# Graph attention over 32,768 edges: the last group's aggregate moved between the two halves of the next group's queries on TensorE

## The diff under test

In TensorE's loop over the groups, `aggregate(g - 1)` now stands behind half 0 and ahead of half 1 of `queries(g + 1, ...)`. The orders of the other engines, all buffers and all waits are as they were.

```diff
                 if g + 1 < NG:
                     at = block_of(g + 1)
                     queries(g + 1, 0, at)
-                if g + 1 < NG:
-                    queries(g + 1, 1, at)
                 if g:
                     aggregate(g - 1)
                 if g + 1 < NG:
+                    queries(g + 1, 1, at)
                     shifts(g + 1, at)
             aggregate(NG - 1)
```

## The computation

```python
q = (z @ Wq + bq).reshape(L, H, D)          # L 1024, H 8, D 64
k = (z @ Wk + bk).reshape(L, H, D)
v = (z @ Wv + bv).reshape(L, H, D)
scores = jnp.einsum('ehd,ehd->eh', q[row], k[col]) * scale + bias   # 32768 edges
m = jax.ops.segment_max(scores, row, num_segments=L)
p = jnp.exp(scores - m[row])
ssum = jax.ops.segment_sum(p, row, num_segments=L)
alpha = p / ssum[row]
out = jax.ops.segment_sum(alpha[:, :, None] * v[col], row, num_segments=L)
```

## Where the time went without the edit

| | before |
|---|---|
| time, median of 3 | 1469.97 us |
| the profiled execution's own time | 1476.11 us |
| its span in the profile | 1474.3 us |
| TensorE (PE) matmul busy | 1264.3 us, 86% |
| VectorE (DVE) busy | 1030.6 us, 70% |
| ScalarE (ACT) busy | 718.2 us, 49% |
| GpSimd (POOL) busy | 671.7 us, 46% |
| the chain that ended last, queries (L1332) and aggregate (L1356) | 12% and 16% of the span |

### Its profile

How to read it: one execution, slowest core, us unless ns; L and a number is a source line. 1 busy time by engine, 2 the same in 40 slices (tenths; PEclk the granted TensorE clock), 3 DMA queues, 4 the chain that set the end, 5 groups by cost and what they waited for, 6 DMA issues and landing times.

```text
span 1474.3 us, 20169 instructions
## 1 busy us (share of the span) xinstructions
PE 1264.3 (86%) x4825; PEld 699.2 (47%) x4865; DVE 1030.6 (70%) x1663; ACT 718.2 (49%) x2412; POOL 671.7 (46%) x737
## 2 busy tenths in 40 slices
PE   2699666644477899999999999899999999998997
PEld 1445222211132477777777777644444444444443
DVE  7625799966589999999999999859321145115066
ACT  1204566544455699999999999912100100101010
POOL 2777777777230688878888888400000000000030
PEclk7899899987799899999999999999999999998999
DMA  9712000000030699999999999830101002000001
GB/s 319 238 62 105 7 13 13 7 8 8 8 132 8 227 337 332 352 345 338 347 350 341 343 350 340 286 145 29 57 1 58 0 0 72 0 0 1 0 15 43
DMA packets 92900, 207.78 MB, mean 141 GB/s; under 512 B 28042, under 2 KB 37386, under 8 KB 92554
## 3 DMA queue, kind: packets, MB, share of 16 engines
q0 software_dynamic: 49088, 151.41, 29.0%
q1 hardware_dynamic: 43722, 55.34, 11.8%
HBM read 191.24 MB, written 15.45 MB: 140 GB/s over the span
## 4 chain that ended last, share of the span: by engine, by line
PE 63%; POOL 17%; issue 8%; DVE 6%; DMA 2%; ACT 2%; SPq 1%; DVEq 0%; POOLq 0%; ACTq 0%
POOL records L445 17%; PE ps L1356 16%; PE ps L1332 12%; PE ps L1426 11%; PE ps L1401 4%; PE ps L1441 4%; PE ps L1439 4%; PE ps L1415 4%; PE ps L1390 2%; PE ps L1453 2%; PE ps L1451 2%; DMA records<-PV,row_i 1%; PE ps L1312 1%; PE ps L1193 1%; DVE PV L984 1%
## 5 line engine op out<-in xcount | busy, mean ns | idle before, releaser
L445 POOL DMA_INDIRECT records<-PV,row_i x256 | 266.8, 1042 | 106.7 <-issue 105.1
L505 POOL TENSOR_TENSOR Xw<-Xw,VECw 128x512 f32<-128x512 f32 x8 | 11.4, 1459 | 478.4 <-PE ps L1441 478.4
L1332 PE MATMUL ps<-W,ohT 128*128 x817 | 192.3, 385 | 15.0 <-DVE PR L920 8.9
L466 POOL DMA_INDIRECT KV<-kv_table,dst_i x140 | 136.4, 974 | 76.0 <-PE ps L1315 38.0
L1426 PE MATMUL ps<-CT,Xw 128*128 128x512 f32 x384 | 168.4, 601 | 2.1 <-DVE Xw L804 2.1
L925 DVE TENSOR_REDUCE score<-PR 128x32 f32<-128x2048 f32 x71 | 161.6, 2275 | 0.0
L519 ACT ACTIVATE std<-var_e 128x1 f32<-128x1 f32 (+2 forms) x35 | 7.1, 204 | 253.6 <-DVE var_e L782 253.6
L580 ACT ACTIVATE TR<-iota_c,recs 128x128 bf16<-128x128 int16 x284 | 90.7, 390 | 81.4 <-DMA recs<-records 65.4
L1282 PE MATMUL ps<-W,oh_b 128*128 128x512 bf16 x280 | 71.8, 402 | 68.3 <-DVE W L888 68.3
L1332 PEld LDWEIGHTS ps<-W,ohT 128*128 128x128 bf16 x852 | 82.7, 98 | 97.2 <-issue 18.7
L1426 PEld LDWEIGHTS ps<-CT,Xw 128*128 128x128 f32 x384 | 74.1, 193 | 95.6 <-issue 92.4
(11 more groups left out here) (238 smaller groups left out, 2407.8 us busy)
## 6 DMA issues: line engine op xcount, KB each, us to landing
inv_degree<-codes SPq DMA_DIRECT2D x71, 128.0 KB, 4.5
W<-weights_t SPq DMA_DIRECT2D x6, 1024.0 KB, 6.6
kv_table<-PR SPq DMA_DIRECT2D x8, 516.0 KB, 2.7
Xw<-in_x SPq DMA_DIRECT2D x2, 2048.0 KB, 9.4
records<-PV,row_i POOLq DMA_INDIRECT x256
weights_t<-ACC SPq DMA_DIRECT2D x3, 1024.0 KB, 5.0
weights_t<-KV SPq DMA_DIRECT2D x3, 1024.0 KB, 5.2
KV<-kv_table,dst_i POOLq DMA_INDIRECT x140, 6.0
```

Of the source, the lines that this page charges most:

```text
L445: nc.gpsimd.indirect_dma_start(out=records[:, :], out_offset=bass.IndirectOffsetOnAxis(ap=row_i[:, t:t + 1], axis=0), in_=rec_src[:, t, :] ...
L466: nc.gpsimd.indirect_dma_start(out=kvr[g % NGATHER][:, j, :], out_offset=None, in_=kv_table[:, :], in_offset=bass.IndirectOffsetOnAxis(ap= ...
L1332: last = mm(ps[:, j, :], ohT[:, g % 2, j, :], Qs[:, s, at, :], start=s == 0, stop=s == 2)
```

## Expected

It took a ring between TensorE and VectorE to bound the edge stage: 7.34 us plus two hand-overs, 7.4 us a group against 6.5. Over 70 groups 0.85 x 70 = 60 us, so 1470 + 60 = 1530 us, range 1510 to 1550.

## Timing with the edit

New time over old: 1.0501, so slower.

The changed kernel takes 1543.59 us (median of 4 runs, 1539.82 to 1545.14) against 1469.28 us (4 runs, 1467.32 to 1471.55). The ratio is 1.0501 with a 95% interval of 1.0477 to 1.0526: 5% slower, 74.3 us. Its profiled execution has a span of 1542.1 us, 67.8 us above that of the kernel before. That difference is smaller than 74.3 because the profiled execution of the kernel before, at 1476.11 us, lay 6.8 us above that kernel's median.

What follows compares the result with a forecast made beforehand.

Steps and rivals of the forecast that it cites:

- half 1 of the queries: On TensorE, between aggregate and second products: half of 2.37 us plus the last matmul's tail, 1.35 us a turn.
- three smaller terms: Per turn: aggregate 3.67 us; second products 1.18 and flush to values' end 1.14; two hand-overs raising 7.34 to 7.4 us.
- TensorE and VectorE are both full, so the change can pay only in waits, and there are almost none: Edge stage: 98.14 and 99.49 us busy of 100; TensorE waits only 0.20 us, ahead of some groups' queries.
- The aggregate comes to its wait before the values are made: On TensorE, the aggregate comes 1.2 us sooner against a margin of 0.64 us; alone, half a microsecond once.
- The ring, 7.4 us a turn: Aggregate, half 1 of next queries, second products, flush, values wait in a circle once per group: 7.4 us against 6.5.
- The aggregate's term: On TensorE, the aggregate's part of one turn: 3.67 us.
- Second products, flush and values: On VectorE: second products 1.18 us, half of 2.35, then 1.14 us from the products' end to the values' end.
- The hand-overs: Two passes between TensorE and VectorE in each turn, taking the sum from 7.34 to 7.4 us.
- ScalarE and the gathers hide: In the edge stage, their work needs at most today's 6.5 us a group and fits inside the longer turn.
- The aggregate fills TensorE's 0.20 us of waiting, 1463 us: Rival on TensorE: without a ring, waits fill in about half the groups, 7 us sooner; chance of over 0.3% faster 0.03.
- the prediction's tail: On TensorE, the last matmul's extra time at the end of the queries' half, included in that half's 1.35 us.

## Afterwards

### Why the prediction was right

The prediction was 1530 us in a range of 1510 to 1550, slower with a chance of 0.93. Measured was 1543.59 us, slower by 5%. The mechanism was the one predicted; one term of its sum, half 1 of the queries, was read too short, and three smaller terms were off as well, one of them the other way.

**The cause.** The main cause of the 74 us is a ring of waits between TensorE and VectorE that makes one turn per group of edges: aggregate, half 1 of the next queries (tiles 2 and 3), the products of that half (the second products), flush, values, next aggregate. It takes 7.56 us, where a group took 6.53 us before, with VectorE 99.49 us of 100 busy, and there are 71 groups, so 70 turns. The runs that show it: with flush and values moved ahead of the second products on VectorE, and TensorE's new order kept, the kernel took 1471.55 us, the same as before the change (ratio 1.0008, interval 0.9993 to 1.0022). With values alone moved ahead, the ring closes through flush, for which the aggregate also waits, as it writes over the sums that flush reads; a turn took 7.01 us and the kernel 1504.81 us. With other VectorE work of 0.45 us a group, the making of selectors, moved into the ring, a turn took 8.00 us and the kernel 1572.33 us. The time follows the turn: 0.55 us more of it, from 7.01 to 7.56, cost 38.8 us, near 70 x 0.55 = 38.5; 0.44 us more, to 8.00, cost 28.7 us, near 70 x 0.44 = 31.

**Step by step.**

- *TensorE and VectorE are both full, so the change can pay only in waits, and there are almost none.* This held. With flush and values ahead of the second products, TensorE has the new order and VectorE is still 98.94 us busy of 100; no time was gained.
- *The aggregate comes to its wait before the values are made.* It does: TensorE stands idle 0.97 us ahead of it in each group. But that wait is no cause in itself. With only two of the aggregate's four tiles between the halves, tile 0 still starts 0.11 us behind the values, and the kernel took 1478.05 us, 0.6% above the kernel before.
- *The ring, 7.4 us a turn.* The links were right, the sum was 0.15 us short. The aggregate's term was 3.67 us, its length from start to end; from its start to that of half 1 it measured 3.58, since half 1 begins (765.87) before the aggregate's last matmul ends (762.29 + 3.75 = 766.04). Half 1 of the queries was put at 1.35 us and measured 1.46. Second products, flush and values were put at 2.32 us and measured 2.37 (767.37 to 769.74). The hand-overs were given 0.06 us and took 0.14, 0.04 to VectorE and 0.10 to TensorE. The aggregate's error of 0.09 us the other way hid a part of these. Over 70 groups 0.15 us is 10.5 us, most of the 13.6 us between 1530 and 1543.59. Another 1.5 us or so is in the prediction's own working: it multiplied 0.85 us a group by 70, while 7.4 less the 6.53 us that its rows give is 0.87. The rest, under 2 us, is not accounted for.
- *ScalarE and the gathers hide.* They do. ScalarE waited 66.5 us in 56 groups for their logits, 1.19 us each, and GpSimd's gathers waited for values.
- *The aggregate fills TensorE's 0.20 us of waiting, 1463 us.* This rival, given a small chance, did not happen, nor did it when moving flush and values had opened the ring (1471.55 us).

**The term that was mis-sized.** Half 1 of the queries was taken as half of 2.37 us, read from a row of the kernel before that counts 11 matmuls (766.83 to the aggregate at 769.20). The code issues 12 there, and the weight loads of the same group count 12. So one record is missing, and the row starts late. Another group of the kernel before has them all, by its timeline:

```profile
760.27 2.76 PE L1332 MATMUL ps<-W,ohT 128*128 x12 [0.21 <-DVE PR L920]
...
762.87 3.67 PE L1356 MATMUL ps<-PV,W 128*128 128x260 f32 x16
```

From 760.27 to the aggregate at 762.87 it is 2.60 us; half of it and the prediction's tail of 0.17 us (2.54 less 2.37) give 1.47, and 1.46 was measured. So the tail was sized well enough. In the kernel after, the queries' line says (ns, shortest, median, longest of one matmul):

```profile
L1332 PE MATMUL ps<-W,ohT x852: 376/379/634, 483.7 to 1016.1; 128*128 x171
```

One matmul of 512 columns lasts 379 ns at the granted clock of 1.00, but twelve of them take 2.60 us from the first start to the aggregate, one per 217 ns. Whoever waits for the last one pays the 379: for six, 5 x 217 + 379 = 1464 ns, and 1.46 us was measured. The Trainium skill, page "TensorE: Matmul & The Clock Gate", section "Single matmul latency", gives (398 + columns) / 2.4 ns for a single bf16 matmul at the upper clock, which is 379 ns for 512 columns; the trace agrees to the nanosecond.

**How the gap could mislead.** The Trainium skill, page "Perfetto Trace Analysis", section "Optimization Strategy", says that the same gap repeating on the engine that should be saturated can point to too few buffers. Here the 0.97 us gap repeats in every group, and it went away with every buffer as it was, when flush and values were moved ahead of the second products (1471.55 us). The order of work was enough to make the gap and to remove it; no run added a buffer.

**What stays open.** With half of the aggregate moved the kernel is 0.6% (interval 0.4% to 0.84%) slower than the kernel before, though with half of the aggregate out of the ring its turn is no longer the longest path. In its trace TensorE's own path takes 6.53 us a group, as long as a group took before, and in about every second group flush starts 0.14 us behind the end of the aggregate's second part, which it needs. Neither was tested, so the cause of this 0.6% is not shown.

### What to carry to other kernels

When two engines each run a fixed order and feed each other, write down the ring that a new order closes: what must wait behind the moved piece, what that feeds, and what stands behind it on the other engine, back to the moved piece. If one turn is longer than the fullest engine's work per turn, the turn sets the pace, however much slack the engines show; here a turn of 7.56 us took the place of 6.53 us. What made it so was a long piece (the aggregate, 3.58 us) placed ahead of a short one (half 1 of the queries, 1.46 us) that the other engine needs. It can be mended on either side: on TensorE the short piece goes ahead of the long one, as in the kernel before (1469.28 us), or on VectorE what the long piece waits for goes ahead of what waits for the short one (1471.55 us).

### What the runs showed that was not expected

- From the start-to-start distances of the changed kernel's own trace, the length of other rings could be summed well: 7.0 forecast (the steps add up to 7.02) and 7.01 measured when values alone moved ahead and the ring closed through flush, 8.0 forecast and 8.00 measured when the selectors were moved into it. The prediction's sum, from lengths of the kernel before, missed by 0.15 us.
- With flush and values moved ahead of the second products, the new order on TensorE was neither faster nor slower than the old (1471.55 us, ratio 1.0008). Two different orders of TensorE and of VectorE gave the same time, as VectorE was full in both (99.49 and 98.94 us of 100).
